# A Mamba-2 block with a mixture of experts on one core: skip term as an ACT copy and a DVE sum, gating on GpSimd, one batched sum of dt*A

## The chip, the core and the metric

The kernel runs on one core of a Trainium2 chip. Five engines work side by side, each with an instruction queue of its own: TensorE (PE in the profile, with its weight loads as PEld), VectorE (DVE), ScalarE (ACT), GpSimd (POOL) and SyncE (SP, which issues most DMAs). They wait for one another by semaphores only. The metric is the device time of a run in microseconds; three runs of the kernel before gave 770.68, 773.28 and 773.36 us, median 773.28.

## The reference

The input is 8 sequences of 512 tokens with 256 features. Each passes a Mamba-2 layer and a layer of routed experts, both behind a layer norm and with a residual. The part that matters here, cut:

```python
proj = x @ W_in.T                       # x: layer norm of the input
z, xBC, dt_raw = ...                    # 512, 640 and 4 columns
xc = silu(conv_b + sum(xp[:, k:k+L, :] * conv_w[:, k] for k in range(4)))
x_ssm, B, C = ...                       # 4 heads of 128; state size 64
dt = softplus(dt_raw + dt_bias);  A = -exp(A_log)
y = _ssd(x_ssm, dt, A, B, C) + x_ssm * D[:, None]      # scan + skip term
y = y * rsqrt(mean(y * y) + EPS)
x1 = x + (y * silu(z)) @ W_out.T
# then: layer norm, router, top 6 of 64 experts, at most 48 tokens an expert
#       in order of token for each group of 256, plus a shared expert
```

`_ssd` is the chunked scan: with a running sum of dt*A within a chunk, y = (C B^T, weighted by exp of differences of that sum) times x dt, plus C times the state that the chunk found, decayed. The kernel uses chunks of 128 tokens.

## The kernel before

**Stages and loop.** A sequence passes three stages: A (layer norm, projection, conv, dt), B (the scan, four tiles of 128 tokens) and C (output product, residual, second norm, router, shared expert, rows to HBM). Iteration `it` runs A of sequence it+1, B of it and C of it-1 at once. `schedule` (L368) writes iterations -1 and 0 out, loops three times over a pair (odd, then even), and writes out 7 (no A) and 8 (C alone). Every second iteration DVE also runs `take`, the rounds of max and match-replace over 512 tokens that pick each expert's tokens. After iteration 8 comes the expert stage: 32 pairs of experts, with rows gathered and results scattered by indirect DMA. It is not touched.

**Order.** There is no scheduler: for every engine a function `iteration` lists its work, in the order in which it will run, and the queues are served strictly in that order. An instruction at a queue's head that waits holds up all behind it. PE's list is interleaved from "slots": m8, m4 to m7 are the projections that feed the conv, m0 to m3 those of z, the rest belong to C. They share two PSUM banks by turns, so that m1, for instance, waits until conv has read m7, and down1 until z_silu(1) has read m1.

**Stage B, tile j, before.** PE `front` (L470): transposes x (bank bXT), makes the differences of the sums of dt*A by a product with `datri` (bank bSEG), and fills bSM with C B^T, the transpose of B and C, and three small products of dt*A (the running sums for 4 heads and the totals). ACT `scale_x` and `seg_exp` read these; `seg_exp` also takes the exponential `ec` of the six small columns (L867). DVE `read_small` (L1304) masks C B^T into `cbm` and copies the rest into `sm`; `decays` (L1316) makes `bd` and `cs`, and waits for `ec`. POOL `decay_in` (L1075) makes `datri`, `weigh` (L1088) `Wt`. PE `turn_c` and `back` (L512) then sum y in bank bY, per head:

```python
mm(bY[...h], dskip_diag[:, h], xc[:, par, h, tile], start=True, stop=False)   # L537
last = mm(bY[...h], xd[:, b, h], Wt[:, b, h], start=False, stop=(j == 0))     # L538
if j > 0:
    last = mm(bY[...h], S[:, b, a], csT[:, b, h], start=False, stop=True)     # L540
```

The skip term is thus a product with a diagonal matrix, made once (L1072). A product in float32 appears in the trace as two passes. ACT `square` (L895) reads bY; POOL `sum_squares` (L1107) adds the four heads; DVE `tile_out` (L1345) reads bY again and multiplies it with silu(z), from `sz`, into `g`. Slot `ssq` sums the squares over channels, `out0` and `out1` (L596) multiply `g` with W_out, and the factor of the norm is applied afterwards.

**Beside it.** DVE's share of stage A is `conv` (three operations a slot on 512 columns, reading a bank, L1291 and L1294), `dt_stage` (a chain of 16 small operations, each waiting for the one before, L1257 to L1279) and `z_silu` (L1301). ACT has `tap`, `conv_tanh` (two operations), `z_tanh`, and the norm; POOL `conv_silu` (L1105) and the roots. `choose_groups` (L1410) and `route_groups` are DVE's part of the router.

## Time and profile before

| | |
|---|---|
| median of three runs | 773.28 us |
| the profiled execution: time, span | 767.86, 766.1 us |
| PE busy | 610.9 us (80%), 3217 matmuls |
| DVE busy | 522.6 us (68%), 1588 |
| ACT busy | 293.8 us (38%), 704 |
| POOL busy | 266.2 us (35%), 278 |
| L537, skip product | 54.2 us, x256, 295 ns each |
| L1350, DVE reads bY | 22.1 us, x32, 690 ns each |
| mean granted clock of PE | 0.910 |

Busy time is what an engine spent inside instructions; matmuls overlap, so 295 ns is not the distance from one to the next. The span contains the three passes of the loop between about 111 and 508 us, and the expert stage from about 611 us on. A busy share says little about what a cut is worth: for that one reads the chain that ended last, that is, the sequence of instructions, each released by the one before it, that leads to the last instruction.

### The profile page before, as it was taken

Reading aid. Unit: us, or ns where it says so; the run is one execution under the profiler, and the core shown is the slowest. Engines: PE = TensorE matmul, PEld = TensorE weight load, DVE = VectorE, ACT = ScalarE, POOL = GpSimd, SP = SyncE. Lnnn points to the kernel's source line nnn. Section 1 sums busy time; section 2 is a strip of 40 time slices with the busy share of each in tenths; the row PEclk is TensorE's granted clock in tenths of the full one; section 3 lists DMA queues with packets and bytes.
Section 4 is the critical chain, followed back from the end, with each engine's and each line's share of the span. In section 5 each row is a group of like instructions: output and inputs, shape, how many; then the busy total and the mean of one; then the engine's idle time right before and its main releaser. Section 6 shows DMA issues by size and latency. Waiting matters only on the chain.

```text
span 766.1 us, 11317 instructions
## 1 busy us (share of the span) xinstructions
PE 610.9 (80%) x3217; PEld 409.9 (54%) x3217; DVE 522.6 (68%) x1588; ACT 293.8 (38%) x704; POOL 266.2 (35%) x278
## 2 busy tenths in 40 slices
PE   3758898999988898998989899897865188576770
PEld 2326566657646665764656576565653175344450
DVE  1634748887897888789788868977687945352430
ACT  3344443553553345355344545423201034232340
POOL 4132424332432334243233415233212044545452
PEclk9988898899999989999999999998996679897895
DMA  9000200102102010210201020020020548887732
GB/s 295 16 0 1 62 1 1 36 1 90 36 0 91 1 35 0 89 34 0 90 0 35 0 89 7 0 89 1 0 90 0 154 126 230 194 210 187 187 54 28
DMA packets 37360, 49.09 MB, mean 64 GB/s; under 512 B 4064, under 2 KB 32448, under 8 KB 37184
## 3 DMA queue, kind: packets, MB, share of 16 engines
q1 hardware_dynamic: 32320, 40.17, 17.1%
q0 software_dynamic: 4992, 8.39, 6.3%
q8 instruction: 16, 0.26, 0.2%
q14 instruction: 32, 0.26, 0.1%
HBM read 34.63 MB, written 12.88 MB: 62 GB/s over the span
## 4 chain that ended last, share of the span: by engine, by line
DVE 37%; PE 27%; issue 17%; DMA 11%; ACT 5%; POOL 2%; DVEq 1%; POOLq 0%; ACTq 0%; SPq 0%
DMA out_y<-cth,sidxi 8%; PE bR L581 8%; DVE acc L1291 6%; PE bR L596 3%; DVE dtv L1270 2%; DMA g<-rows,idxT 2%; DVE first L1499 2%; DVE acc L1294 2%; DVE keys L1502 2%; PE bY L537 2%; DVE sc L1392 2%; DVE xr L1240 1%; PE bSEG L491 1%; PE bY L538 1%; DVE gm L1423 1%
## 5 line engine op out<-in xcount | busy, mean ns | idle before, releaser
L581 PE MATMUL bR<-xnT,win 128*128 128x512 f32 x288 | 156.2, 681 | 26.7 <-DVE acc L1294 24.9
L581 PEld LDWEIGHTS bR<-xnT,win 128*128 128x128 f32 x288 | 57.3, 214 | 87.7 <-issue 50.6
L1105 POOL TENSOR_TENSOR xc<-cth,acc 128x512 f32<-128x512 f32 x40 | 51.0, 1275 | 145.2 <-ACT cth L834 144.6
L1291 DVE SCALAR_TENSOR_TENSOR acc<-bR,cw,acc 128x511 f32<-128x511 f32 x80 | 59.8, 747 | 22.6 <-ACT acc L827 19.6
L1112 POOL TENSOR_TENSOR sq<-sq 128x256 f32<-128x256 f32 x32 | 23.3, 727 | 117.2 <-ACT sq L901 117.2
L596 PE MATMUL bR<-wout,g 128*128 128x256 f32 x256 | 60.3, 396 | 2.4 <-DVE ms L1359 2.4
L1201 POOL DMA_INDIRECT out_y<-cth,sidxi x24 | 38.3, 1595 | 67.5 <-DMA out_y<-cth,sidxi 31.2
L596 PEld LDWEIGHTS bR<-wout,g 128*128 128x128 f32 x256 | 50.2, 199 | 10.5 <-DVE ms L1359 3.2
L537 PE MATMUL bY<-xc,dskip_diag 128*128 128x128 f32 x256 | 54.2, 295 | 0.9 <-ACT csT L877 0.9
L538 PE MATMUL bY<-Wt,xd 128*128 128x128 f32 x256 | 51.4, 284 | 0.0
L1096 POOL TENSOR_TENSOR Wt<-Ex,cbm 128x512 f32<-128x512 f32 x32 | 42.2, 1320 | 18.6 <-issue 16.0
L1189 POOL DMA_INDIRECT g<-rows,idxT x32 | 31.5, 983 | 42.7 <-issue 42.7
L537 PEld LDWEIGHTS bY<-xc,dskip_diag 128*128 128x128 f32 x256 | 41.2, 200 | 8.9 <-issue 8.9
L827 ACT ACTIVATE acc<-bR,cb,cw 128x512 f32<-128x512 f32 x40 | 31.1, 777 | 30.2 <-PE bR L581 29.7
L538 PEld LDWEIGHTS bY<-Wt,xd 128*128 128x128 f32 x256 | 40.8, 201 | 0.0
L901 ACT ACTIVATE sq<-bY 128x512 f32<-128x512 f32 x32 | 19.0, 593 | 51.1 <-PE bY L540 40.8
L540 PE MATMUL bY<-csT,S 128*128 128x128 f32 x192 | 37.9, 280 | 0.0
L716 PE MATMUL bXT<-ident,g 128*128 128x128 f32 x64 | 15.4, 325 | 28.0 <-DMA g<-rows,idxT 27.1
L842 ACT ACTIVATE zth<-bR 128x512 f32<-128x512 f32 x32 | 19.1, 598 | 46.8 <-PE bR L581 46.7
L832 ACT ACTIVATE cth<-acc 128x512 f32<-128x512 f32 x40 | 25.0, 626 | 30.9 <-DVE acc L1294 30.4
L891 ACT ACTIVATE xd<-bXT,dth 128x128 f32<-128x128 f32 x128 | 36.5, 378 | 0.0
L1350 DVE TENSOR_TENSOR g<-bY,sz 128x512 f32<-128x512 f32 x32 | 22.1, 690 | 18.9 <-ACT sq L901 18.1
(222 smaller groups left out, 1350.1 us busy)
## 6 DMA issues: line engine op xcount, KB each, us to landing
rows<-xr SPq DMA_DIRECT2D x8, 640.0 KB, 3.3
xin<-in_x SPq DMA_DIRECT2D x8, 512.0 KB, 3.7
xres<-in_x SPq DMA_DIRECT2D x8, 512.0 KB, 5.9
out_y<-yo SPq DMA_DIRECT2D x8, 512.0 KB, 5.0
wgu<-in_w_gate SPq DMA_DIRECT2D x16, 192.0 KB, 2.8
wgu<-in_w_up SPq DMA_DIRECT2D x16, 192.0 KB, 3.6
wdr<-in_w_down SPq DMA_DIRECT2D x16, 192.0 KB, 4.2
xc<-in_w_gate SPq DMA_DIRECT2D x16, 192.0 KB, 3.8
```

The lines of the kernel that those rows point to most:

```text
L537: mm(bY[:, h * P:(h + 1) * P], dskip_diag[:, h], xc[:, par, h, tile], start=True, stop=False)
L538: last = mm(bY[:, h * P:(h + 1) * P], xd[:, b, h], Wt[:, b, h], start=False, stop=(j == 0))
L540: last = mm(bY[:, h * P:(h + 1) * P], S[:, b, a], csT[:, b, h], start=False, stop=True)
L581: last = mm(dst[:], win[:, k, m * P:(m + 1) * P], xnT[:, k, :], start=(k == 0), stop=(k == KD - 1))
L596: last = mm(dst[:, half * D:(half + 1) * D], g[:, par, h, j * P:(j + 1) * P], wout[:, h], start=(h == 0), stop=(h == H - 1))
L827: fn(acc[:, n % 2], bR[BANK[CONV[n]]][:], ACT.Identity, bias=cb[:, c:c + 1], scale=cw[:, c, 3:4]).then_inc(tap_ready, 1)
L891: last = fn(xd[:, j % 2, h], bXT[:, h * HD:(h + 1) * HD], ACT.Copy, scale=dth[:, par, j * H + h:j * H + h + 1])
L1096: tt(Wt[:, b], Ex[:, b], cbm[:, b].rearrange("p (o q) -> p o q", o=1).to_broadcast([P, H, P]), ALU.mult).then_inc(w_ready, 1)
L1105: tt(xc[:, par, c], cth[:, n % 2], acc[:, n % 2], ALU.mult).then_inc(xc_ready, 1)
L1189: nc.gpsimd.indirect_dma_start(out=xg[:, n], out_offset=None, in_=rows[:, :], in_offset=bass.IndirectOffsetOnAxis(ap=idxT[:, i:i + 1], axis=0)
L1201: nc.gpsimd.indirect_dma_start(out=out[:, :], out_offset=bass.IndirectOffsetOnAxis(ap=sidxi[:, t:t + 1], axis=0), in_=oc[:, t % 4], in_off ...
L1291: stt(a[:, k:L], src[:, 0:L - k], cw[:, c, 3 - k:4 - k], a[:, k:L], ALU.mult, ALU.add).then_inc(conv_step, 1)
```

## The change

It has five parts.

1. **Skip term.** The diagonal and its 16 products an iteration (L537) go. ACT writes D * x into `g` ahead of the scan, one head (512 tokens) an operation, in the new `skip`: heads 0 to 2 within the tail of the iteration before, between the tanh operations of z, head 3 behind the first exponentials of the sequence's own iteration. DVE's `tile_out` now adds bY to `g`, and signals `ysum_ready`.
2. **Gating.** POOL's new `gate` multiplies `g` in place with `sz`, tile by tile; `out0` waits for the last of them.
3. **Squares.** ACT's `square` reads the sum from `g` and waits for DVE's sum, no longer for PE's y; it stands later in ACT's queue.
4. **Sums of dt*A.** The three small products are made for all four tiles at once in tile 0 (16 and 8 columns for 4 and 2), copied once by DVE (`cum`) and go through one exponential an iteration. `decays` waits for it in tile 1 alone.
5. **Order on POOL.** Each `sum_squares` stands behind the next tile's `weigh`, and each `gate` behind a `conv_silu` or the last sum of squares.

```diff
-                tr(bSM[:, P:2 * P], xc[:, par, 4, tile], ident[:])
-                dcol = dA[:, par, j * H:(j + 1) * H]
-                last = mm(bSM[:, 2 * P:2 * P + H], tri[:], dcol, start=True, stop=True)
...
+                last = tr(bSM[:, P:2 * P], xc[:, par, 4, tile], ident[:])
+                if j == 0:
+                    first_, tot, end = 2 * P, 2 * P + TILES * H, 2 * P + CUM
+                    mm(bSM[:, first_:tot], tri[:], dA[:, par], start=True, stop=True)
+                    for hl in range(2):
+                        last = mm(bSM[hl * N:(hl + 1) * N, tot:end], ones[:, 0:N],
+                                  dA[:, par].rearrange("p (n b) -> p n b", b=2)[:, :, hl], start=True, stop=True)
...
-                    mm(bY[:, h * P:(h + 1) * P], dskip_diag[:, h], xc[:, par, h, tile], start=True, stop=False)
-                    last = mm(bY[:, h * P:(h + 1) * P], xd[:, b, h], Wt[:, b, h], start=False, stop=(j == 0))
+                    last = mm(bY[:, h * P:(h + 1) * P], xd[:, b, h], Wt[:, b, h], start=True, stop=(j == 0))
...
+            def skip(s, par, h):
+                act.wait_ge(xc_ready, at(s, 5, h + 1))
+                if h == 0 and (some(s) or s >= 2):
+                    act.wait_ge(projC_ready, 1 + at(s - 2, len(C_SLOTS), C_SLOTS.index("out1")))
+                fn(g[:, par, h], xc[:, par, h], ACT.Copy, scale=dsk[:, h:h + 1]).then_inc(skip_ready, 1)
...
-            def square(s, j):
-                act.wait_ge(y_ready, at(s, TILES, j))
+            def square(s, par, j):
+                act.wait_ge(ysum_ready, at(s, TILES, j))
...
-                fn(sq[:, j % 2].rearrange("p h q -> p (h q)"), bY[:], ACT.Square).then_inc(sq_ready, 1)
+                fn(sq[:, j % 2], g[:, par, :, j * P:(j + 1) * P], ACT.Square).then_inc(sq_ready, 1)
...
+            def gate(s, par, j):
+                if j == 0:
+                    pool.wait_ge(sz_ready, at(s, 4, 3))
+                tile = g[:, par, :, j * P:(j + 1) * P]
+                tt(tile, tile, sz[:, par, :, j * P:(j + 1) * P], ALU.mult).then_inc(g_ready, 1)
...
             def tile_out(s, par, j):
                 dve.wait_ge(y_ready, at(s, TILES, j))
-                dve.wait_ge(sq_ready, at(s, TILES, j))
...
-                tt(g[:, par, :, j * P:(j + 1) * P], bY[:].rearrange("p (h q) -> p h q", h=H),
-                   sz[:, par, :, j * P:(j + 1) * P], ALU.mult).then_inc(g_ready, 1)
+                if j == 0:
+                    dve.wait_ge(skip_ready, at(s, H, H - 1))
+                tile = g[:, par, :, j * P:(j + 1) * P]
+                tt(tile, bY[:].rearrange("p (h q) -> p h q", h=H), tile, ALU.add).then_inc(ysum_ready, 1)
```

The order of the lists shows best in the built programs. First ACT, at the end of a loop iteration, from the last conv tap to the tanh of z of slot m1; before:

```order
L827 ACTIVATE acc<-bR,cb,cw 128x512
L837 REGISTER_ALU
L842 ACTIVATE zth<-bR 128x512
L901 ACTIVATE sq<-bY 128x512
L831 REGISTER_ALU
L832 ACTIVATE cth<-acc 128x512
L834 ACTIVATE cth<-cth 128x512
L837 REGISTER_ALU
L842 ACTIVATE zth<-bR 128x512
```

and now:

```order
L827 ACTIVATE acc<-bR,cb,cw 128x512
L871 REGISTER_ALU
L872 ACTIVATE g<-xc,dsk 128x512
L837 REGISTER_ALU
L842 ACTIVATE zth<-bR 128x512
L906 ACTIVATE sq<-g 128x512
L831 REGISTER_ALU
L832 ACTIVATE cth<-acc 128x512
L834 ACTIVATE cth<-cth 128x512
L872 ACTIVATE g<-xc,dsk 128x512
L837 REGISTER_ALU
L842 ACTIVATE zth<-bR 128x512
```

Two skip operations (L872) have come in, one ahead of each tanh of z, and the square, in its old place, reads `g` for bY. Second POOL, in a loop iteration from tile 1's weigh to the second conv_silu (xc is conv_silu, sq and ss are sum_squares, datri is decay_in, Wt is weigh); before:

```order
L1096 TENSOR_TENSOR Wt<-Ex,cbm 128x512
L1101 ISA
L1104 REGISTER_ALU
L1105 TENSOR_TENSOR xc<-cth,acc 128x512
L1112 TENSOR_TENSOR sq<-sq 128x256
L1114 TENSOR_TENSOR ss<-sq 128x128
L1084 TENSOR_TENSOR datri<-tri,dA 128x512
L1090 REGISTER_ALU
L1096 TENSOR_TENSOR Wt<-Ex,cbm 128x512
L1101 REGISTER_ALU
L1105 TENSOR_TENSOR xc<-cth,acc 128x512
```

and now, from the same conv_silu:

```order
L1115 TENSOR_TENSOR xc<-cth,acc 128x512
L1129 REGISTER_ALU
L1131 TENSOR_TENSOR g<-g,sz 128x4x128
L1094 TENSOR_TENSOR datri<-tri,dA 128x512
L1100 REGISTER_ALU
L1106 TENSOR_TENSOR Wt<-Ex,cbm 128x512
L1122 TENSOR_TENSOR sq<-sq 128x256
L1124 TENSOR_TENSOR ss<-sq 128x128
L1111 REGISTER_ALU
L1115 TENSOR_TENSOR xc<-cth,acc 128x512
L1131 TENSOR_TENSOR g<-g,sz 128x4x128
```

Between conv_silu and decay_in stands a gate (L1131) where the two operations of sum_squares stood; these have moved behind the next weigh, and a second gate follows the next conv_silu.

## Rows read from the trace of the kernel before

**Rows 1.** The page's chain that ended last, by engine.
```profile
DVE 37%; PE 27%; issue 17%; DMA 11%; ACT 5%; POOL 2%; DVEq 1%; POOLq 0%; ACTq 0%; SPq 0%
```

**Rows 2.** Stretches: engines' busy us (instructions), then clock, DMA share, GB/s.
```profile
core 0: us, PE busy (x) PEld busy (x) DVE busy (x) ACT busy (x) POOL busy (x), PEclk, DMA share, GB/s
244.00:311.00 67.00, 60.44 (x303) 40.20 (x303) 57.59 (x159) 28.01 (x62) 23.29 (x24) 0.92 0.10 30
311.00:378.00 67.00, 62.16 (x348) 42.73 (x347) 53.59 (x151) 32.47 (x74) 23.32 (x24) 1.00 0.14 42
```

**Rows 3.** The chain in order of time, 300 to 335: start, us, what.
```profile
307.54 3.44 PE bR L581 x8
...
329.47 0.79 ACT acc L827
```

**Rows 4.** The same view of both clocks: pairs of L537, small products.
```profile
61.95 0.43 PE bY L537 x2
...
312.94 0.12 PE bSM L497 x2
313.06 0.21 PE bSM L499 x4
...
323.44 0.22 PE bY L537 x2
```

**Rows 5.** The chain by line, 45 to 113 and 505 to 546, then its end in iteration 7.
```profile
by line: PE bR L581 33.4%; PE bY L537 7.5%; PE bY L538 6.5%; PE bSEG L491 5.1%; DVE acc L1291 4.2%; DVE cs L1324 4.0%; PE bY L540 4.0%; PE bCS L524 3.3%; issue 3.1%; PE bXT L487 2.6%; ACT xn L803 2.5%; ACT xn L798 2.4%; PE bSM L494 2.4%; PE
...
by line: issue 12.9%; PE bY L537 7.6%; DVE keys L1502 7.5%; DVE first L1499 6.6%; PE bR L581 6.3%; PE bY L538 6.3%; PE bY L540 5.9%; DVE cs L1324 4.6%; PE bSEG L491 4.2%; PE bCS L524 4.2%; PE bTR L562 3.9%; DVE st6c L1226 3.5%; DVE x L1371 
...
556.09 0.61 ACT sq L901
```

**Rows 6.** Timeline of ACT and DVE, 366 to 370, and L827's min/median/max ns.
```profile
366.04 0.60 ACT L901 ACTIVATE sq<-bY 128x512 f32<-128x512 f32 x1 [2.08 <-PE bY L540]
...
368.50 0.60 ACT L842 ACTIVATE zth<-bR 128x512 f32<-128x512 f32 x1 [0.69 <-PE bR L581]
...
366.94 0.69 DVE L1350 TENSOR_TENSOR g<-bY,sz 128x512 f32<-128x512 f32 x1
369.13 0.69 DVE L1301 SCALAR_TENSOR_TENSOR sz<-zth,bR 128x512 f32<-128x512 f32 x1 [1.51 <-ACT zth L842]
...
L827 ACT ACTIVATE acc<-bR,cb,cw x30: 777/777/779, 128.4 to 494.8; 128x512 f32<-128x512 f32 x30
```

**Rows 7.** Two DVE lines in 111 to 508: ns min/median/max.
```profile
L1270 DVE SCALAR_TENSOR_TENSOR dtv<-dtv x42: 174/175/1277, 135.6 to 471.1; 128x16 f32<-128x16 f32 x42
...
L1423 DVE TENSOR_SCALAR gm<-grp x6: 1237/1242/1247, 164.6 to 494.9; 128x32 f32<-128x32 f32 x6
```

**Rows 8.** Timeline of DVE's dt chain and of POOL beside it, 335 to 342.
```profile
335.59 2.53 DVE L1270 SCALAR_TENSOR_TENSOR dtv<-dtv 128x16 f32<-128x16 f32 x7
...
336.61 1.27 POOL L1105 TENSOR_TENSOR xc<-cth,acc 128x512 f32<-128x512 f32 x1 [5.44 <-ACT cth L834]
340.74 1.04 POOL L1084 TENSOR_TENSOR datri<-tri,dA 128x512 f32<-128x512 f32 x1
```

**Rows 9.** Timeline of DVE and POOL at tile 2, and L1423 in iteration 7.
```profile
279.49 0.29 DVE L1314 COPY sm<-bSM 128x134 f32<-128x134 f32 x1
280.12 1.34 DVE L1321 TENSOR_TENSOR bd<-sm,Ex 128x256 f32<-128x256 f32 x1 [0.34 <-ACT ec L867]
281.39 1.48 DVE L1324 SCALAR_TENSOR_TENSOR cs<-sm,ec 128x256 f32<-128x256 f32 x1
284.89 0.43 DVE L1393 TENSOR_TENSOR sbz<-sc,bias_b 128x256 f32<-128x256 f32 x1
...
279.91 1.27 POOL L1096 TENSOR_TENSOR Wt<-Ex,cbm 128x512 f32<-128x512 f32 x1 [3.34 <-issue]
281.27 1.31 POOL L1105 TENSOR_TENSOR xc<-cth,acc 128x512 f32<-128x512 f32 x1
...
554.02 0.18 DVE L1423 TENSOR_SCALAR gm<-grp 128x32 f32<-128x32 f32 x1
```

More of the change, by code:

```diff
@@ L920, in iteration @@
                     seg_exp(it, 0)
+                    cumulative_exp(it, par)
+                    skip(it, par, H - 1)
                 if hasA:
@@ L930, in iteration @@
                     act.wait_ge(consts_ready, 2)
+                    act.wait_ge(abc_ready, 2)
                 if hasB:
-                    square(it, 0)
                     scale_x(it, par, 1)
@@ L936, in iteration @@
                     tap(a, 0)
+                if hasB:
+                    square(it, par, 0)
+                if hasA:
                     dt_exp(a)
@@ L945, in iteration @@
                     copy_mid(c, 0)
-                if hasB:
-                    square(it, 1)
                 if hasC:
@@ L952, in iteration @@
                     seg_exp(it, 2)
+                    square(it, par, 1)
                 if hasA:
@@ L964, in iteration @@
                 if hasB:
-                    square(it, 2)
                     scale_x(it, par, 3)
@@ L970, in iteration @@
                 if hasB:
+                    square(it, par, 2)
+                if hasB:
                     copy_c(it, 3)
@@ L974, in iteration @@
                     tap(a, 4)
+                    skip(a, 1 - par, 0)
                     z_tanh(a, 0)
                 if hasB:
-                    square(it, 3)
+                    square(it, par, 3)
                 if hasA:
                     conv_tanh(a, 4)
+                    skip(a, 1 - par, 1)
                     z_tanh(a, 1)
                     z_tanh(a, 2)
+                    skip(a, 1 - par, 2)
                     z_tanh(a, 3)
@@ L1133, in iteration @@
                     weigh(it, 0)
-                    sum_squares(it, par, 0)
                 if hasC:
@@ L1139, in iteration @@
                     weigh(it, 1)
+                    sum_squares(it, par, 0)
                 if hasA:
@@ L1142, in iteration @@
                 if hasB:
-                    sum_squares(it, par, 1)
+                    gate(it, par, 0)
                     decay_in(it, par, 3)
                     weigh(it, 2)
+                    sum_squares(it, par, 1)
                 if hasA:
                     conv_silu(a, ap, 1)
+                if hasB:
+                    gate(it, par, 1)
+                if hasA:
                     conv_silu(a, ap, 2)
                 if hasB:
+                    weigh(it, 3)
                     sum_squares(it, par, 2)
-                    weigh(it, 3)
                 if hasA:
@@ L1154, in iteration @@
                 if hasB:
+                    gate(it, par, 2)
                     sum_squares(it, par, 3)
+                    gate(it, par, 3)
                 if hasA:
@@ L1339, in state @@
                     for a in range(2):
-                        last = stt(S[:, nb, a], S[:, b, a], ec[:, b, H + a:H + a + 1],
+                        last = stt(S[:, nb, a], S[:, b, a], ec[:, par, total + a:total + a + 1],
                                    bCS[:, 2 * P + a * HD:2 * P + (a + 1) * HD], ALU.mult, ALU.add)
@@ L1568, in iteration @@
                 if hasB:
-                    decays(it, 0)
+                    decays(it, par, 0)
                 if isinstance(it, int) and it == -1:
@@ L1586, in iteration @@
                 if hasB:
-                    state(it, 0)
+                    state(it, par, 0)
                     tile_out(it, par, 0)
                     read_small(it, 1)
-                    decays(it, 1)
+                    decays(it, par, 1)
                 if hasA:
@@ L1605, in iteration @@
                     read_small(it, 2)
-                    decays(it, 2)
+                    decays(it, par, 2)
                 if isinstance(it, int) and it == NSEQ:
```

63 lines of the change are left out of this document (28 added, 35 removed).

## The prediction, made blind

> **What bounds the kernel now.** I read the chain of waits first. By engine it is 37% DVE and 27% PE [rows 1], although PE is busy 80% of the span: work taken from PE is worth something only where PE stands on the chain. Then the table of stretches. The loop over sequences runs three times, two iterations each; an iteration takes some 67 us, and DVE is busy 57.6 us in the one with the top-48 rounds and 53.6 in the other, PE 60.4 and 62.2 [rows 2]. The chain inside a pair shows where each counts. From 307.54 to 329.47 us every piece of it is PE's, without a gap (m2, m3, front of tile 0, the output product, back of tile 0, front of tile 1, m8), then passes over ACT to DVE's conv [rows 3]. From there to the last conv of the iteration it is DVE, as it is through the whole iteration with the rounds. So per pair one PE stretch of some 22 us and some 105 us of DVE. The reader should carry two questions into the change: what it adds to DVE, directly or by a stall, and what it takes from PE in that one stretch and in the two iterations outside the loop (0 and 7), where one stage is missing and DVE is slack.
>
> Sums are made against the profiled execution (767.86 us, span 766.1). The runs shown have their median at 773.28, 5.4 us higher; I add the difference found to that median.
>
> **PE part.** Removed: 4 skip products a tile (each two passes, so L537 x8), and for tiles 1 to 3 the small products of dt*A. One pair of passes of L537 is 0.22 us at full clock and 0.43 at the low one, the small ones 0.12 + 0.21 = 0.33 us a tile [rows 4]. Per iteration 16 x 0.22 + 3 x 0.33 = 4.5 us of PE. On the chain inside the loop stands only tile 0's back and tile 1's front of the iteration behind the PE stretch's start: 0.9 + 0.33 = 1.2 us, 3 times: -3.6. The other 7.8 us a pair only lengthen PE's waits. Iteration 0 is mostly PE: L537 is 7.5% of the chain's 68 us there [rows 5] = 5.1 us; with three fronts (1.0), and the waits for the small exponentials (0.6), 6.7. Two things eat into it, worked out below: the port (about 2.0 of DVE work that was nearly on the chain already, costing some 1.3) and the late tanh of z (1.4), plus 0.3 of waits which are then DVE's: -3.7. Iteration 7 has no next tile: 7.6% of 41 us = 3.1, and 1.1 for tile 3's back (one pair at 0.43, three at 0.22), 1.0 fronts, 0.6 exponentials, and 0.6 because DVE no longer waits for ACT's square before it reads bY (0.61 us at 556.09) [rows 5]: -6.4. Dropping the diagonal before the loop I cost at nothing: PE's first product waits for the copy of xnT as well.
>
> **DVE's own work.** tile_out stays one 128x512 operation. It adds instead of multiplying; I cost that at nothing. The copy of the sums adds one small instruction in tile 0, about 0.15 us, on the chain in three iterations: +0.5.
>
> **The tail of the iteration on ACT.** Before: square(3) starts when PE has y (366.04), both conv tanh parts follow, and the tanh of z1 runs at 368.50, released by PE. DVE's z_silu(1) starts at 369.13 after 1.51 us of waiting, and down1 and all that follows hang on it [rows 6]. Now square(3) waits for DVE's sum, which DVE reaches only behind z_silu(0): it ends near 366.94 + 0.69 = 367.63. Queued behind this square stand conv_tanh(4), the new skip(1), then z_tanh(1). 367.66 + 0.5 (square) + 1.3 (two tanh parts) + 0.7 (skip; an ACT operation of 512 columns with a scale from memory is 0.78 [rows 6]) = 370.15: 1.65 us later than 368.50. In both kinds of iteration z_tanh(1) is on the chain. +1.7 x 6 = +10.2. Bounds: 0 if DVE's wait takes it in (there is none to spare in the row), 2.4 if each operation takes its full length and not its pitch.
>
> **Gating on POOL.** Four more 128x512 products with both operands in SBUF, near 1.27 us each as L1105 [rows 8]. POOL has time. But the trace shows DVE operations that stand still while POOL computes: one of the seven equal L1270 steps takes 1.277 us where the median is 0.175, and L1423 is 1.24 in all six loop iterations [rows 7], but 0.18 where POOL is idle; L1321 takes 1.34 where another sum of 256 columns takes 0.43 [rows 9]. The blocked ones have all operands in SBUF; conv, z_silu and tile_out, which read a bank, keep their length. The pattern at 280 us also shows turns: Wt, then bd, then POOL's next operation while cs stands [rows 9]. Now place the gates:
> - gate(0) follows conv_silu(0) at once, and decay_in(3), formerly at 340.74 beside conv, follows it. conv_silu(0) runs from 336.61 in the middle of the dt chain (335.59 to 339.2) and already stops one step [rows 8]. Some six steps remain. Taking turns, gate(0) stops a second (1.1) and decay_in(3) a third (1.04 long, 0.9): +2.0 in each loop iteration. Bounds: 0 (the gate waits elsewhere) and 2.2.
> - gate(1) falls, behind sum_squares(1) and conv_silu(1), into the group scores (L1391 on, whose first SBUF sum starts at 284.89 [rows 9]): +1.6. gate(2) follows conv_silu(3) and hits the masks behind L1423: +1.2.
> - In return decays no longer waits for ACT's small exponential: 0.34 less its own semaphore, 0.3 a tile for three tiles = -0.9. And it starts before weigh rather than behind it: the copy sm ended at 279.49 + 0.29 = 279.78, POOL came at 279.91, bd only at 280.12 [rows 9], while a step that waits for DVE alone follows in 0.03 (2.53 for the seven L1270, less 1.277 and 6 x 0.175, over 6 gaps [rows 7, 8]). Tile 2's bd and tile 3's cs then run free, 0.9 each = -1.8.
> Together +2.0 + 2.8 - 2.7 = +2.1 an iteration, x 6 = +12.6. If decays loses the race as in the rows, 1.2 an iteration more: +7.
>
> A rule on that race: the Trainium skill, "SBUF — State Buffer", section "Who interferes with whom", says that VectorE with two SBUF inputs and a GpSimd operation that reads SBUF lock each other out for a whole instruction, and that the order of issue decides who stands. By it the early bd wins, which is my value; by the order seen in these rows alone the sum would be 7 us higher.
>
> **Sum.** Loop: -3.6 + 0.5 + 10.2 + 12.6 = +19.7. Outside: -3.7 - 6.4 = -10.1. Total +9.6: the profiled execution would be 777.5, the median 782.9; I say 783. The expert stage behind 611 us has no changed instruction.
>
> **Rivals.**
> 1. *The port costs nothing* and the early decays win: gates slide beside conv. Per iteration -2.7 + 1.7 - 0.6 = -1.6, x 6 = -9.6; iteration 0 keeps 5; total -9.6 - 5 - 6.4 = -21: 752. For it: POOL's order against DVE depends on when cth comes. Against it: conv_silu(0) hit the dt chain in all six iterations, and the gate has nothing to wait for behind it. 0.12; with a third left of the port's cost and of the tail's (-8 and -7 of the sum), 767: 0.11.
> 2. *PE is the bound*: 8 x 4.5 = 36 us less, 737. Its 80% speak for it, the chain's 27% against: 0.02.
> 3. *Costs and gains cancel*: both large terms are half, +9.6 - 5.1 - 6.3 = -2: 771.5, or one is, 776 to 777; together 0.18. For it: the tail's two waits may overlap with the port's.
> 4. *The clock falls* (this and my forecast are on the slower side). PE with longer waits is granted the low clock in more stretches, also in the one where it is the chain. The iteration in which PE waits more shows 0.92, the other 1.00 [rows 2]; an L537 pair costs 0.43 instead of 0.22 [rows 4]. The low clock over 3.5 us of PE work in each of three PE stretches adds 3 x 3.5 = 10: 793. It decides once such a stretch lies between 307 and 330. 0.12. The Trainium skill, "TensorE: Matmul & The Clock Gate", Part 1, has the clock follow how busy PE has been, which is this rival's direction.
>
> My forecast has 0.45: 777 to 789 by itself. Range 765 to 792: both ends of the port's and tail's terms except the extreme ones. Within 0.5% is 769.4 to 777.1, what this measurement can tell from no change. Faster 0.25 (rivals 1 and 2), same 0.18 (rival 3), slower 0.57 (the forecast and rival 4).
>
> **What would show it.** In the changed profile: z_tanh(1) some 1.6 us later after the last conv, with ACT's queue ahead of it and DVE waiting 3 us before z_silu(1); three long L1270 steps an iteration, the second under the gate and the third under datri; the masks behind L1423 stretched; decays starting directly behind the copy and one of its parts short; PE with longer idle before m4, m5 and m1; iterations 0 and 7 shorter by 4 and 6 us. I am wrong if the dt chain keeps one long step, if z_silu(1) comes as early as before, or if the loop's iteration is below 67 us.

## The result, and the profile after

| | before | after |
|---|---|---|
| median of the runs | 773.32 us (770.68 to 774.62) | 785.62 us (782.81 to 788.55) |
| ratio, 95% interval | | 1.018 (1.014 to 1.022) |
| profiled execution: time, span | 767.86, 766.1 us | 787.91, 786.2 us |
| PE, DVE busy | 610.9, 522.6 us | 593.0, 540.9 us |
| mean granted clock of PE | 0.910 | 0.867 |

The kernel became slower by 1.8%. The profiled executions lie 20 us apart, more than the medians (12.3): the one of before is below its median by 5.5 us, that of after above by 2.3. Sums between traces are made against the 20; between kernels the ratios count, and 1% is 7.7 us.

First the whole loop. The view by stretches of the kernel before, from the sum of tile 0 in iteration 1 (`tile_out`) to the same instruction in iteration 7, which is six iterations (columns as in [rows 2]):

```profile
127.10:523.50 396.40, 361.06 (x1918) 243.58 (x1917) 330.76 (x917) 176.84 (x398) 138.86 (x144) 0.97 0.11 35
```

and of the changed kernel, between the same two instructions:

```profile
121.60:542.60 421.00, 351.73 (x1606) 221.75 (x1605) 346.41 (x924) 189.21 (x403) 172.40 (x168) 0.91 0.10 33
```

The stretch is 24.6 us longer. DVE is inside instructions for 15.6 us more, with seven instructions more; it is idle for 74.6 us instead of 65.6, 9.0 more. PE has 9.3 us less to do and a clock of 0.91 instead of 0.97. Up to this stretch 5.5 us were won, behind it 1.0 lost: 24.6 - 5.5 + 1.0 = 20.1.

The 15.6 us are, but for some small copies, stalls. The timeline of DVE and POOL in the changed kernel, at the dt chain and at tile 2, answers [rows 8, 9]; below it the lines that answer [rows 7] (ns min/median/max, 121 to 520 us):

```profile
270.61 3.54 DVE L1293 SCALAR_TENSOR_TENSOR dtv<-dtv 128x16 f32<-128x16 f32 x7
274.18 0.96 DVE L1294 SCALAR_TENSOR_TENSOR dtv<-dtv 128x16 f32<-128x16 f32 x1
...
271.63 1.26 POOL L1115 TENSOR_TENSOR xc<-cth,acc 128x512 f32<-128x512 f32 x1 [5.12 <-ACT cth L834]
272.85 1.26 POOL L1131 TENSOR_TENSOR g<-g,sz 128x512 f32<-128x512 f32 x1
274.07 1.04 POOL L1094 TENSOR_TENSOR datri<-tri,dA 128x512 f32<-128x512 f32 x1
...
283.04 0.42 DVE L1348 TENSOR_TENSOR bd<-sm,Ex 128x256 f32<-128x256 f32 x1
283.38 1.50 DVE L1351 SCALAR_TENSOR_TENSOR cs<-sm,ec 128x256 f32<-128x256 f32 x1
284.79 0.81 DVE L1418 TENSOR_SCALAR lex<-lex 128x256 f32<-128x256 f32 x1
287.43 1.29 DVE L1420 TENSOR_TENSOR sbz<-sc,bias_b 128x256 f32<-128x256 f32 x1
...
L1450 DVE TENSOR_SCALAR gm<-grp x6: 1222/1237/1257, 160.1 to 509.8; 128x32 f32<-128x32 f32 x6
L1451 DVE TENSOR_SCALAR gneg<-gm x6: 1194/1195/1196, 161.3 to 511.1; 128x32 f32<-128x32 f32 x6
```

The seven equal steps take 3.54 us (two long ones; 2.53 with one before), the next, of another line, 0.96. Their three stops are conv_silu(0), gate(0) and decay_in(3). `bd` runs free, `cs` behind it does not, and `lex`, `sbz` and `gneg`, which did not stand still before, do so in all six iterations.

The largest new wait is the tail. The same view, ACT and DVE, at the end of iteration 4, the last of the loop's second pass, answers [rows 6]:

```profile
374.45 0.63 ACT L906 ACTIVATE sq<-g 128x512 f32<-128x512 f32 x1 [4.72 <-DVE g L1378]
374.99 0.61 ACT L832 ACTIVATE cth<-acc 128x512 f32<-128x512 f32 x1
375.63 0.63 ACT L834 ACTIVATE cth<-cth 128x512 f32<-128x512 f32 x1
376.17 0.71 ACT L872 ACTIVATE g<-xc,dsk 128x512 f32<-128x512 f32 x1
376.78 0.58 ACT L842 ACTIVATE zth<-bR 128x512 f32<-128x512 f32 x1
...
377.39 0.69 DVE L1324 SCALAR_TENSOR_TENSOR sz<-zth,bR 128x512 f32<-128x512 f32 x1 [2.97 <-ACT zth L842]
```

DVE's last conv ended at 373.22. The tanh of z1 starts 3.56 us later, and stands directly behind square, two tanh parts and skip; before it was 2.08 us, and released by PE. z_silu(1) waits 2.97 us instead of 1.51. This is so in each of the six iterations (2.97 to 3.08): 1.46 x 6 = 8.8.

That 8.8 is close to the 9.0 us of added idle time is a coincidence. By the idle time before each of DVE's instructions in the loop stretch, the waits before z_silu rose by 10.0 us (9.1 to 19.1), those before the first read of a tile's small bank (`cbm`) by 4.7 (5.1 to 9.8), before `yo` by 1.5 and before the residual `x` by 1.6. In return 4.3 us went before `bd` and `cs`, which no longer wait for the small exponential, and 3.6 before the sum, which no longer waits for ACT's square. Two of the new waits hang on no instruction that the change touches. The first stands where the loop jumps back; the timeline of DVE at the second jump, before and after:

```profile
378.49 0.29 DVE L1313 SCALAR_TENSOR_TENSOR cbm<-bSM,tri 128x128 f32<-128x128 f32 x1 [1.79 <-issue]
```
```profile
390.62 0.29 DVE L1334 SCALAR_TENSOR_TENSOR cbm<-bSM,tri 128x128 f32<-128x128 f32 x1 [4.79 <-issue]
```

The second stands before the residual of iteration 7; below it the time that its load of `xres` took in the changed kernel and, last, in the kernel before (view of the tile `xres`):

```profile
534.95 0.88 DVE L1398 SCALAR_TENSOR_TENSOR x<-bR,rms,xres 128x256 f32<-128x256 f32 x2 [1.62 <-issue]
...
DMA to landing us min/median/max: 7.3/7.3/7.3
```
```profile
DMA to landing us min/median/max: 5.9/5.9/5.9
```

The first wait is 3.0 us longer than before. Of the 28 jumps in the 14 traces of this document 24 wait 1.4 to 2.1 us; the other four, 3.2 to 4.8, are in the changed kernel, e2 and e5. Whether the change makes them likelier is not shown. The second, 1.6 us, is for a DMA that was issued at the same point as before (0.48 us behind z_silu(3)) and landed later; the 14 traces have it between 5.5 and 7.3 us. Together they are 4.6 us of the 20.1.

### The profile page after: what moved, and what is told of

It is laid out like the page before. It is cut to its first block and busy times, and to the rows that moved or that the text cites. A ratio compares the mean times of both kernels' runs of the same rounds, so it can differ in the third digit from the quotient of the medians.

```text
span 786.2 us, 10532 instructions
## 1 busy us (share of the span) xinstructions
PE 593.0 (75%) x2817; PEld 379.6 (48%) x2817; DVE 540.9 (69%) x1596; ACT 310.8 (40%) x712; POOL 309.8 (39%) x309
## 5 line engine op out<-in xcount | busy, mean ns | idle before, releaser
L581 PE MATMUL bR<-xnT,win 128*128 128x512 f32 x288 | 168.2, 725 | 55.0 <-DVE acc L1317 52.2
L581 PEld LDWEIGHTS bR<-xnT,win 128*128 128x128 f32 x288 | 61.2, 228 | 121.6 <-DVE acc L1317 60.6
L1106 POOL TENSOR_TENSOR Wt<-Ex,cbm 128x512 f32<-128x512 f32 x32 | 46.5, 1453 | 76.4 <-issue 51.7
L596 PE MATMUL bR<-wout,g 128*128 128x256 f32 x256 | 62.7, 407 | 4.9 <-DVE ms L1386 4.9
L596 PEld LDWEIGHTS bR<-wout,g 128*128 128x128 f32 x256 | 51.9, 206 | 13.8 <-DVE ms L1386 5.7
L827 ACT ACTIVATE acc<-bR,cb,cw 128x512 f32<-128x512 f32 x40 | 31.1, 777 | 42.0 <-PE bR L581 40.4
L896 ACT ACTIVATE xd<-bXT,dth 128x128 f32<-128x128 f32 x128 | 36.4, 370 | 17.7 <-PE bXT L488 17.7
L1122 POOL TENSOR_TENSOR sq<-sq 128x256 f32<-128x256 f32 x32 | 25.3, 791 | 41.4 <-ACT sq L906 41.4
L906 ACT ACTIVATE sq<-g 128x512 f32<-128x512 f32 x32 | 20.1, 628 | 53.2 <-DVE g L1378 53.1
L1324 DVE SCALAR_TENSOR_TENSOR sz<-zth,bR 128x512 f32<-128x512 f32 x32 | 21.4, 683 | 28.3 <-ACT zth L842 28.3
L1131 POOL TENSOR_TENSOR g<-g,sz 128x512 f32<-128x512 f32 x32 | 40.7, 1271 | 0.0
L716 PE MATMUL bXT<-ident,g 128*128 128x128 f32 x64 | 15.4, 326 | 28.1 <-DMA g<-rows,idxT 27.2
L1136 POOL TENSOR_TENSOR nw<-ve,exponent 128x4 f32<-128x4 f32 x8 | 8.9, 1113 | 69.7 <-DVE ve L1258 69.7
L492 PE MATMUL bSEG<-datri,strict 128*128 128x512 f32 x64 | 33.1, 599 | 0.0
```

What stands on the lines that cost most here:

```text
L492: mm(bSEG[:], strict[:], datri[:, b].rearrange("p h q -> p (h q)"), start=True, stop=True).then_inc(seg_ready, 1)
L581: last = mm(dst[:], win[:, k, m * P:(m + 1) * P], xnT[:, k, :], start=(k == 0), stop=(k == KD - 1))
L596: last = mm(dst[:, half * D:(half + 1) * D], g[:, par, h, j * P:(j + 1) * P], wout[:, h], start=(h == 0), stop=(h == H - 1))
L896: last = fn(xd[:, j % 2, h], bXT[:, h * HD:(h + 1) * HD], ACT.Copy, scale=dth[:, par, j * H + h:j * H + h + 1])
L1106: tt(Wt[:, b], Ex[:, b], cbm[:, b].rearrange("p (o q) -> p o q", o=1).to_broadcast([P, H, P]), ALU.mult).then_inc(w_ready, 1)
L1131: tt(tile, tile, sz[:, par, :, j * P:(j + 1) * P], ALU.mult).then_inc(g_ready, 1)
```

## The experiments

Two sums from each trace make the kernels comparable. *Loop* is the stretch between the two instructions named above, *busy* and *idle* are DVE's parts of it. *Stalls* is, over iterations 1 to 7, what DVE's instructions take beyond the shortest usual time of the same form (0.12 us and less not counted). The kernel before had medians of 770.6 us beside e1 to e4, 768.6 beside e5 to e8 and 770.5 beside e9 to e12, against 773.3 beside the changed kernel; so gains are taken from the ratios, at 7.7 us for 1%, and a median in us is not to be held against an expectation that starts from 773.3.

| kernel | ratio to before (95%) | loop | busy | idle | stalls | PE clock in loop |
|---|---|---|---|---|---|---|
| before | 1 | 396.4 | 330.8 | 65.6 | 39.6 | 0.97 |
| changed | 1.018 (1.014 to 1.022) | 421.0 | 346.4 | 74.6 | 57.3 | 0.91 |
| e1 tail | 1.022 (1.019 to 1.025) | 421.5 | 353.4 | 68.1 | 64.6 | 0.88 |
| e2 gates | 1.006 (1.004 to 1.008) | 411.6 | 340.6 | 71.0 | 51.4 | 0.92 |
| e3 both | 1.021 (1.018 to 1.025) | 419.8 | 349.5 | 70.3 | 60.8 | 0.91 |
| e4 batched alone | 0.982 (0.979 to 0.986) | 390.9 | 324.8 | 66.1 | 32.9 | 0.96 |
| e5 fill | 1.034 (1.031 to 1.037) | 425.1 | 346.5 | 78.6 | 57.2 | 0.92 |
| e6 tail2 | 1.007 (1.004 to 1.010) | 412.4 | 346.4 | 66.0 | 57.9 | 0.90 |
| e7 quiet | 0.978 (0.975 to 0.981) | 389.4 | 329.2 | 60.2 | 41.4 | 0.94 |
| e8 no skip products | 0.991 (0.988 to 0.995) | 394.9 | 331.8 | 63.1 | 40.7 | 0.96 |
| e9 quiet2 | 0.959 (0.955 to 0.962) | 376.7 | 318.7 | 58.0 | 30.7 | 0.97 |
| e10 quiet3 | 0.959 (0.956 to 0.963) | 376.7 | 310.9 | 65.8 | 21.7 | 0.95 |
| e11 quiet, filled | 0.982 (0.977 to 0.987) | 390.0 | 329.4 | 60.6 | 41.8 | 0.97 |
| e12 decay3 | 1.015 (1.011 to 1.019) | 418.1 | 346.3 | 71.8 | 57.3 | 0.92 |

**The tail on ACT.** The first try moved the squares behind the tanh:

```
-    square(it, par, 3)
     conv_tanh(a, 4)
+    z_tanh(a, 1)
+    square(it, par, 3)
     skip(a, 1 - par, 1)
-    z_tanh(a, 1)
     z_tanh(a, 2)
```

> The changed kernel with one thing moved on ACT: z_tanh(1) now follows conv_tanh(4) at once, and square(3) and skip(1) stand behind it. Mine: the late tanh of z1 costs what DVE waits more before z_silu(1) (2.97 us against 1.51), so 1.5 to 1.7 us an iteration come back in six iterations: 9 to 10 us less than the changed kernel, about 776. Rival A: the wait only changes its name, because square(3) now comes later, and with it POOL's sums, gate(3) and conv_silu(4), on which the next iteration's first front depends: 784 to 786. Rival B: both, some 4 us less: 781.

Rival A came true, though by another way than it says: 1.022, no gain. The timelines of PE, ACT, POOL and DVE of this kernel, at the tail of one iteration:

```profile
375.97 3.05 PE L581 MATMUL bR<-xnT,win 128*128 128x512 f32 x4 [2.39 <-DVE acc L1318]
...
379.06 0.60 ACT L842 ACTIVATE zth<-bR 128x512 f32<-128x512 f32 x1 [1.82 <-PE bR L581]
379.55 0.62 ACT L906 ACTIVATE sq<-g 128x512 f32<-128x512 f32 x1
...
380.25 0.72 POOL L1123 TENSOR_TENSOR sq<-sq 128x256 f32<-128x256 f32 x1 [7.61 <-ACT sq L906]
381.46 1.26 POOL L1132 TENSOR_TENSOR g<-g,sz 128x512 f32<-128x512 f32 x1
382.69 1.26 POOL L1116 TENSOR_TENSOR xc<-cth,acc 128x512 f32<-128x512 f32 x1
383.92 2.21 POOL L1095 TENSOR_TENSOR datri<-tri,dA 128x512 f32<-128x512 f32 x2
...
384.06 1.17 DVE L1474 SCALAR_TENSOR_TENSOR sel<-lex,gm 128x256 f32<-128x256 f32 x1
385.27 1.15 DVE L1476 TENSOR_TENSOR tmp<-sel,sc 128x256 f32<-128x256 f32 x1
```

Three things ate the gain. The late square put POOL's whole queue behind it, so that decay_in stops `sel` and `tmp` (0.43 each in the changed kernel): from z_silu(1) to z_silu(3) 8.37 us instead of 6.9 or 7.8 there, and the stalls rise from 57.3 to 64.6. The late gate(3) also holds up the output product, and DVE waits 15.4 us before its residuals in the loop instead of 11.5. And with ACT no longer late, PE is: its four passes for z1 take 3.05 us at the low clock where they take 2.00 at the full one ([rows 3] has eight in 3.44). In the trace they ended 2.9 to 3.2 us behind the last conv in three of the six iterations, 2.04 in the others. In the changed kernel they were as slow in three (3.0 to 3.6 us), with at most 0.1 us of harm, as ACT came at 3.56 anyway.

The second try also moves POOL's part away:

```
 ACT:   conv_tanh(a, 4); z_tanh(a, 1); skip(a, 1 - par, 1); z_tanh(a, 2)
        square(it, par, 3)
        skip(a, 1 - par, 2); z_tanh(a, 3)
 POOL:  gate(it, par, 2); conv_silu(a, ap, 4)
        next iteration: decay_in(0); decay_in(1); sum_squares(it - 1, ap, 3); gate(it - 1, ap, 3)
```

> The first mending of ACT's tail won 1.48 us before z_silu(1) where PE's m1 kept the full clock, but lost it again: the sums of the squares and gate(3) on POOL then fell on sel and tmp of DVE (sz1 to sz3 8.37 us instead of 6.9), and m1 at the low clock became the late one in three of six loop iterations. Here square(3) stands behind z_tanh(2), and POOL has conv_silu(4) and both decay_in ahead of sum_squares(3) and gate(3), so that these fall beside z_silu(2), z_silu(3) and DVE's wait for the next front. Mine: z_silu(1) 2.7 us behind the last conv instead of 4.2 (up to 3.8 where m1 has the low clock), sz1 to sz3 6.9: 1.5 x 6 less 1 x 3 for the clock, 6 to 9 us less than the changed kernel: 777 to 780. Rival: the sum of squares of the tile before now comes too late for ssq and the output product, and what z gains, the next residual loses: 785.

Measured 1.007: 1.1% less than the changed kernel, 8.6 us, and the loop's idle time is back at 66.0 from 74.6. Its stalls stay. z_silu(1) came 2.7 us behind the conv in three iterations and 3.8 to 4.4 in the three others, with the low clock on m1: only half of the iterations got the full 1.46 us back. By instruction, DVE waits 5.7 us less before z_silu in the loop (19.1 to 13.4) and 5.6 less before `cbm` (9.8 to 4.2), of which 3.1 is the long wait at the jump, and 3.0 more before the residual (11.5 to 14.5): the rival, in small. So a cost of the tail is shown, but not its size: that the 8.6 us equal the tail's 8.8 is in part luck.

**The places of the gates.**

```
 POOL:  conv_silu(a, ap, 0)
-       gate(it, par, 0)
-       decay_in(it, par, 3)
        weigh(it, 2)
+       decay_in(it, par, 3)
        sum_squares(it, par, 1); conv_silu(a, ap, 1)
-       gate(it, par, 1)
        conv_silu(a, ap, 2)
+       gate(it, par, 0); gate(it, par, 1)
        weigh(it, 3)
```

> The changed kernel with POOL's queue in another order: gate(0) and gate(1) both stand behind conv_silu(2), where DVE is at the conv of channel block 3 and at the state and sum of tile 2, which read a bank; decay_in(3) stands behind weigh(2). Nothing of POOL but conv_silu(0) then falls in the dt chain, and gate(1) not in the group scores. Mine: the dt chain is back to one long step (2.0 us an iteration) and the group scores lose 1.6: up to 3.6 x 6 = 21 us, of which the new places may take a third back: 764 to 772. Rival A: POOL's instructions stop DVE wherever they stand, so nothing comes back: 783 to 786. Rival B: only the dt chain's part comes back: 774.

Measured 1.006, 9.3 us less than the changed kernel: less than mine (14 to 21), well off rival A, and nearest to rival B (11.6), by which only the dt chain's part comes back. The dt chain has one long step again (over 42 steps 10.8 us of stalls less), which is 1.8 an iteration against my 2.0. The group scores did not come free: `sbz` still stalls for 2.6 us, `lex` for 5.9 instead of 3.7, and `cs` of tile 3, now beside gate(1), for 6 more. POOL's work does not stop costing by being moved, it has to be moved to where DVE reads a bank.

> Both moves of the two kernels before, in one. If the tail on ACT and the port are separate costs on one chain of DVE, the gains add: 9.5 + 14 to 21 less than the changed kernel, 755 to 762, which is below the kernel before. If both hid behind each other (the tail's wait grows as DVE gets earlier), only the larger one shows: 766 to 772.

Both moves in one: 1.021, neither expectation. The first tail's damage (stalls 60.8, and 16.1 us of waits before the residual, where e2 has 9.9) undid all that the gates' move gave.

To see the split I moved decay_in(3) alone behind weigh(2):

> The changed kernel with decay_in(3) behind weigh(2) and nothing else moved: gate(0) stays behind conv_silu(0). By the prediction's split the third long step of the dt chain goes (0.9 a loop iteration, the second, under gate(0), stays at 1.1): 5.4 us less, 780, of which lex may take back up to 0.4 an iteration (stalled 5.9 instead of 3.7 us in the kernel with both moved): 780 to 783. Rival: the order matters as a whole, and gate(0) alone costs what both did: 785.

Measured 1.015, 2.3 us less than the changed kernel (the intervals overlap). Locally the step is as predicted: the dt chain's stalls fall from 17.4 to 12.7 us, 0.8 an iteration. But the sum of all stalls is unchanged, 57.3: `lex` now stalls for 5.9 us instead of 3.7, and in the group scores, reached at another moment of POOL's queue, `hi` for 5.7 instead of none and `sbz` for 2.6 instead of 5.2.

**The batched sums alone.** The kernel before with part 4 of the change and nothing else:

> The kernel before with one part of the change alone: the batched sums of dt*A, their one exponential, and decays that waits for the copy of the small bank and no longer for ACT's small exponential (skip products, gating and squares as before). Mine: 0.3 x 3 an iteration for the waits and 0.9 x 2 for decays that win the race against weigh, less 0.5 for the copy and with 1 us for the shorter fronts: 15 to 17 us less than the kernel before: 757. Rival: the decays lose the race as before and only the waits go: 3 to 5 us less: 769. Rival: the wait for the exponential was cover for weigh, which is now the late one: 773, no change.

Measured 0.982, 13.8 us less than before, where I had 15 to 17; that the run's 757.0 us are the expected 757 comes from a kernel before at 770.6. The working is further off. In the loop only 5.5 us went, not 15; 5.2 went in iteration 0, from z_silu(3) of iteration -1 to the same instruction of iteration 0. The kernel before, then this one, then the kernel without skip products (below), over that stretch:

```profile
50.30:109.20 58.90, 47.27 (x239) 30.72 (x238) 32.31 (x71) 28.36 (x65) 21.38 (x22) 0.86 0.07 21
```
```profile
48.70:102.40 53.70, 42.35 (x221) 27.49 (x220) 31.16 (x72) 27.85 (x62) 22.01 (x22) 0.94 0.08 23
```
```profile
50.00:109.30 59.30, 46.16 (x207) 28.22 (x206) 32.39 (x72) 28.36 (x65) 21.34 (x22) 0.80 0.07 21
```

And the early decays win their race, but the loser is only the next one in line. The timeline of DVE in this kernel, and its lines over the loop:

```profile
271.51 0.28 DVE L1319 COPY sm<-bSM 128x128 f32<-128x128 f32 x1
271.90 0.42 DVE L1328 TENSOR_TENSOR bd<-sm,Ex 128x256 f32<-128x256 f32 x1
272.24 1.49 DVE L1331 SCALAR_TENSOR_TENSOR cs<-sm,ec 128x256 f32<-128x256 f32 x1
273.66 1.35 DVE L1399 TENSOR_SCALAR lex<-lex 128x256 f32<-128x256 f32 x1
...
L1399 DVE TENSOR_SCALAR lex<-lex x6: 1351/1354/1357, 141.7 to 467.2; 128x256 f32<-128x256 f32 x6
```

`bd` is free (0.42 instead of 1.34 [rows 9]); `lex`, 0.28 before, pays with 1.35. Stalls 32.9 instead of 39.6, 1.1 us an iteration where I took 1.8. With the waits for the exponential it is the same: 4.1 us of them went, and 2.2 came back before the sum and 2.5 before conv.

Against this kernel the other parts of the change (skip term, gates, squares, order) together cost 3.6%.

**What PE's saved passes are worth.** The kernel before without L537 (e8 leaves the term D * x out of y; nothing else differs), and the changed kernel (later also the quiet one) with every product of Wt made twice:

```
-    mm(bY[...], dskip_diag[:, h], xc[:, par, h, tile], start=True, stop=False)      (e8)
+    mm(bY[...], xd[:, b, h], Wt[:, b, h], start=True, stop=True)                    (e5, e11: once more)
     last = mm(bY[...], xd[:, b, h], Wt[:, b, h], start=True, stop=(j == 0))
```

> The kernel before without its skip products (the term Dskip * x is left out of y; nothing else differs): the price of that PE work by itself. By the prediction: 0.9 x 3 in the loop, 4 in iteration 0, 4 in iteration 7: 10 to 11 us less than the kernel before: 761 (760 to 763). If PE bounds the loop: 8 x 3.5 = 28 us less: 745. If the clock takes back what the work gives: no change, 769 to 773.

> The changed kernel, in which every product of Wt and xd is made twice, the second over the first: it gives PE back exactly the passes that the removed skip products had (L537 x8 less, 0.22 us a pair at full clock). If PE's saved passes are worth what the prediction gave them (0.9 x 3 in the loop, some 4 in iteration 0, some 4 in iteration 7): 785.6 + 11 = 796. If the clock theory holds (a PE that waits more is granted the low clock in more stretches, and the kernel pays for it on the chain): the clock comes back to about 0.91 and takes the price back with it, 782 to 788. If PE is the bound: 785.6 + 28 = 814.

> The quiet kernel (751.4) with every product of Wt and xd made twice, as in the filled one before. There the passes cost 9 to 12 us at once with a clock of 0.881 instead of 0.867. If the passes cost only what they take on the chain: again 9 to 12 us more, 761 to 763. If in a kernel whose DVE is faster PE is nearer to the bound: 765 or more. If the clock pays: 752 to 756.

Taken out of the kernel before, the passes gave 6.6 us (my expectation 10 to 11), put back into the changed one they cost 12.4 (my 11), and in the quiet kernel 2.6, with intervals that overlap. In the filled kernel's trace 2.5 us more than in the changed one's are again waits at the loop's jump (4.76 and 4.56 us), so not all of the 12.4 need be the passes. PE is not the bound, and the price of the same passes depends on the rest. In e8 the loop gained only 1.5 us and iteration 0 nothing (58.9 to 59.3, rows above): PE waited there for DVE's `cs` instead (3.8 us, 2.3 before), and its clock fell from 0.86 to 0.80. Filling raised the clock from 0.867 to 0.881 and from 0.884 to 0.910. That did not pay for the passes in the changed kernel, and nearly did in the quiet one.

**A quiet place for each of POOL's instructions.** On top of e6:

```
 POOL:  conv_silu(a, ap, 0)
-       gate(it, par, 0); decay_in(it, par, 3)
        weigh(it, 2)
+       decay_in(it, par, 3)
        sum_squares(it, par, 1); conv_silu(a, ap, 1)
-       gate(it, par, 1)
        conv_silu(a, ap, 2); weigh(it, 3); sum_squares(it, par, 2); conv_silu(a, ap, 3)
-       gate(it, par, 2)
+       pool.wait_ge(conv_step, at(a, 10, 8))       # first step of the last conv
+       gate(it, par, 0); gate(it, par, 1); gate(it, par, 2)
        conv_silu(a, ap, 4)
```

> The same tail, and the gates where DVE reads a bank or waits: gates 0, 1 and 2 wait for the first step of the conv of the last block and run beside it, z_silu(0) and the sum of tile 3; decay_in(3) behind weigh(2). If the port and the tail are the whole of what the change lost, the stalls of DVE's SBUF operations in iterations 1 to 7 fall from 57 us to the 33 that the kernel with the batched sums alone has, and z_silu(1) comes 1.5 us earlier: 785.6 - 24 - 6 to 9 = 753 to 757, with the products that PE saves below the kernel with the batched sums alone by 0 to 10: 745 to 757. Rival: PE, with longer waits, gets the low clock in more places and eats the gain: 762 to 770.

Measured 0.978, 756 us on the scale of 773.3, at the upper end of what I expected. The timelines of POOL and DVE in this kernel:

```profile
354.03 3.72 POOL L1132 TENSOR_TENSOR g<-g,sz 128x512 f32<-128x512 f32 x3 [2.00 <-DVE acc L1317]
...
353.98 0.75 DVE L1317 SCALAR_TENSOR_TENSOR acc<-bR,cw,acc 128x510 f32<-128x510 f32 x1
354.76 0.75 DVE L1320 SCALAR_TENSOR_TENSOR acc<-bR,cw,acc 128x509 f32<-128x509 f32 x1
355.43 0.68 DVE L1327 SCALAR_TENSOR_TENSOR sz<-zth,bR 128x512 f32<-128x512 f32 x1
356.02 0.68 DVE L1381 TENSOR_TENSOR g<-bY,g 128x512 f32<-128x512 f32 x1
358.22 0.69 DVE L1327 SCALAR_TENSOR_TENSOR sz<-zth,bR 128x512 f32<-128x512 f32 x1 [1.51 <-ACT zth L842]
```

Three gates run back to back, and the conv steps beside them keep 0.75, z_silu 0.68, the sum 0.68: all of them read a bank. z_silu(1) waits 1.51 again in all six iterations. Against e6 this is 2.9%, 22 us, with the same instructions. Against the batched sums alone (0.982) it is 0.4%, with intervals that overlap: so placed, the other parts of the change cost nothing and gain little.

Then two old instructions of POOL went to such places as well:

```
+       pool.wait_ge(dt_ready, at(a, 1))
        conv_silu(a, ap, 0)
-       weigh(it, 2)
+       pool.wait_ge(ysum_ready, at(it, TILES, 1))
        decay_in(it, par, 3)
+       weigh(it, 2)
```

> The kernel with the quiet places for the gates and the mended tail, and two more of POOL's instructions put beside DVE work that reads a bank: conv_silu(0) waits for dt_ready (the end of the dt chain), decay_in(3) for the sum of tile 1. Mine: the last long step of the dt chain goes (6.6 us of stalls in iterations 1 to 7 with the former, 1.1 in each of six), and the stall of lex with it (5.9): 751.4 - 10 to 12 = 740. Rival: what POOL does later is now waited for (weigh(2) by the back of tile 2, ct0 by the next front): 748 to 752.

Measured 0.959, 1.9% or 15 us less than e7, where I had 10 to 12. The chain's lines in this kernel:

```profile
L1298 DVE SCALAR_TENSOR_TENSOR dtv<-dtv x42: 174/175/177, 126.6 to 442.7; 128x16 f32<-128x16 f32 x42
```

No long step is left in 42 (two of seven had been long in the changed kernel). Last, weigh(1) to weigh(3) got a `pool.wait_ge(cs_ready, at(s, 3, j - 1))`:

> As the kernel before this one, and weigh(1) to weigh(3) wait for DVE's cs of the same tile, so that decays is never stopped by Wt (15.0 us of stalls of cs in iterations 1 to 7). Mine: up to 15 us less than the kernel before this one on DVE, of which PE's back, that waits for Wt half a microsecond longer, takes some: 728 to 735 if that one is at 740. Rival: Wt is on the chain of y and of tile_out, and the wait gives nothing: no change against it.

The rival came true: 0.959. The stop is gone, as this line of it shows (418 ns the median, 1.5 us where Wt stood in the way):

```profile
L1358 DVE SCALAR_TENSOR_TENSOR cs<-sm,ec x18: 410/418/426, 122.1 to 465.0; 128x256 f32<-128x256 f32 x18
```

but what DVE no longer spends inside instructions (318.7 to 310.9 us) it spends waiting (58.0 to 65.8): 3.2 us more before conv, 2.2 before `lex` and 1.7 before the sum, which waits for Wt through PE.

## Why the prediction was right, and where it was not

- **Time and direction.** 783 predicted, 785.6 measured, slower as forecast. The sum behind it was +9.6, the medians lie 12.3 apart and the profiled pair 20.1, of which 4.6 are the two waits of the section on the result. The changed kernel's four runs fall into two pairs, near 783 and near 788, and the profiled one is of the second; whether the 783 lack these waits no trace shows. So that the median was met within 3 us is in part luck, the more as terms below were wrong in opposite directions. By parts, between the same z_silu(3) of both traces:

| part | predicted | trace |
|---|---|---|
| before iteration 0 | 0 | -1.3 (50.3 to 49.0) |
| iteration 0 | -3.7 | -4.1 (58.9 to 54.8) |
| loop | +19.7 | +22.8 (400.0 to 422.8) |
| iteration 7, to the sum of tile 3 | -6.4 | +1.0 (47.6 to 48.6) |
| behind it | 0 | +1.7 (209.3 to 211.0) |

- **Port and gates, (2.0 + 2.8 - 1.8) x 6 = +18 of stalls.** Stalls rose by 15.4 us in the loop stretch (17.7 with iteration 7), in the places that were named, the three long dt steps, the group scores and the masks: 1.8 an iteration for the dt chain, but 0.86 for `sbz` and 1.0 for `gneg` against 1.6 and 1.2. `bd` and `cs` stall for 10.5 us less, which is the 1.8 an iteration for the early decays, but `lex`, which was not named, takes 3.7 back (in e4 6.5). The rule on the race (the Trainium skill, "SBUF — State Buffer", section "Who interferes with whom") held in that `bd`, issued first, ran free; what the rows add is that POOL's operation then stops the next DVE instruction, so winning one race saves less than the stall that it removes.
- **The decays' shorter waits, -0.9 x 6 = -5.4, and PE in the loop, -3.6.** The first came in its place, with 4.3 us; in e4 it came too (4.1), and other waits grew by as much, so that DVE's idle time there is 66.1 against 65.6. Of the second nothing can be seen: e8 gives 1.5 for the skip products where I took 2.7, and DVE waits longer for PE's banks (`cbm` without the long wait at the jump +1.7, `yo` +1.5). Not in the sum at all were the 3.6 us that DVE no longer waits for ACT's square. The loop's miss of 3.1 is no larger than the 3.0 us at the jump; without them these errors cancel.
- **The tail, +10.2.** 8.8 in the trace. The queue, its order and the missing slack were as written; the 0.2 us an iteration too much is in the pitch of the tanh parts and skip, and in 1.65 rounded to 1.7. What e6 gained (8.6) is not the same sum: in three of its iterations the low clock on m1 would have made z_silu(1) late without ACT.
- **Iteration 0, -3.7.** The size came, but for another reason. I took most of it from the skip products; alone they give nothing there (e8), the batched sums alone give 5.2 (e4). In the changed kernel filling costs 3.4 there (58.2): the passes seem to count only once the wait for `cs` is gone.
- **Iteration 7, -6.4: wrong.** This is the failed step: 7.4 us of the 10.5 by which the sum was short. e8 gives the passes 1.2 us there (46.4), where I had read 3.1 as the share of L537 in the chain and added 1.1 for tile 3; and the batched sums, priced at -1.6 there for fronts and exponentials, made it 1.3 longer when alone (e4, 48.9). 1.6 us of the miss are the late load of `xres`. Two things that the step left out stand in the trace. First, DVE's `xr`, before and after:

```profile
526.89 1.37 DVE L1240 TENSOR_SCALAR xr<-x,mvc,nwc 128x256 f32<-128x256 f32 x4
...
528.31 0.92 PE L562 MATMUL bTR<-ident,xr 128*128 128x128 f32 x3 [0.61 <-DVE xr L1240]
```
```profile
545.92 3.65 DVE L1263 TENSOR_SCALAR xr<-x,mvc,nwc 128x256 f32<-128x256 f32 x4
...
547.07 1.31 POOL L1131 TENSOR_TENSOR g<-g,sz 128x512 f32<-128x512 f32 x1
548.34 1.08 POOL L1094 TENSOR_TENSOR datri<-tri,dA 128x512 f32<-128x512 f32 x1
...
549.63 1.13 PE L563 MATMUL bTR<-ident,xr 128*128 128x128 f32 x4 [2.89 <-DVE xr L1263]
```

  With no conv_silu to wait for, POOL runs through its queue here, sums, gate(0), decay_in(3), and DVE gets one step in between two of POOL's: 2.3 us more, for which PE waits, on the chain. In e2, without the gate and decay_in(3) in that place, the same four stall for 0.6 us, and the part takes 45.6 us (520.6 to 566.2) instead of 48.6. The prediction counted the port in the six loop iterations and put it at nothing in iteration 7, without a reason, although its own rows had a tensor_scalar with one tensor as input stopped (L1423). The same section of the Trainium skill lists VectorE's tensor_scalar among those that can take the shared ports in their two-port modes; the rows agree in that the four stand still, and do not show in which mode they ran. Second, the clock: the stretches of iteration 7 by tile sums, before and after,

```profile
523.50:534.90 11.40, 7.27 (x47) 6.22 (x48) 7.25 (x17) 2.31 (x6) 3.25 (x4) 0.70 0.01 1
534.90:546.80 11.90, 10.27 (x69) 8.56 (x67) 7.82 (x21) 3.91 (x12) 3.40 (x5) 0.86 0.00 0
```
```profile
542.60:554.70 12.10, 5.76 (x33) 4.70 (x34) 9.73 (x16) 1.98 (x4) 6.75 (x7) 0.58 0.00 0
554.70:565.90 11.20, 9.47 (x57) 7.91 (x56) 8.52 (x21) 3.78 (x10) 4.06 (x4) 0.75 0.01 1
```

  fell from 0.70 to 0.58 and from 0.86 to 0.75, in a part where PE is most of the chain. In e4, whose `xr` is not stopped, it is 0.73 for the second of them, and that tile took 12.8 us instead of 11.9.
- **The clock rival, 0.12.** Half true. The clock fell in the loop (0.97 to 0.91) and in iteration 7, as the rival says, but not in iteration 0 (0.86 to 0.88). In the loop of the changed kernel it cost little at z_silu(1), being behind ACT's tail; in e1 it cost 1 us in each of three iterations once the tail was gone; in iteration 7 it may have taken part of what PE's saved work should have given. What a clock alone is worth was not measured, since every kernel that changes it changes PE's work or waits too.
- The rivals "the port costs nothing" and "PE is the bound" fall: e7 and e9 show what the port cost, e5 and e8 what PE does.

Open is what makes the wait at the loop's jump long at times, and how the rest of iteration 7's miss divides between the stalled `xr` and the clock. The part behind iteration 7 is longer by 1.7 us, but in the traces of this document it takes anything from 205.6 to 211.2 us, although no kernel changes it. Not tested is how much of e9's gain the kernel before would have had from waits on its own conv_silu(0), decay_in(3) and weigh(2), without the change.
